# A message-passing layer and an attention layer on one core: first-layer steps in another order, two more score slots, another way to the row maximum

## The chip, the cores and the metric

One core of a Trainium2 chip runs the whole kernel. The metric is the device time of one execution in microseconds (us), the median of three runs. The core has five engines with a queue each: PE (matrix multiply, into PSUM banks), DVE (vector), ACT (scalar and activation), POOL (general purpose) and SP, which here only starts DMAs. Each engine works through its own list in order; they meet at semaphores.

## The reference

Input is `x` (4096 rows of 256), a symmetric boolean matrix `adj` (4096 x 4096, true diagonal, about one entry in 128 true) and the weights.

```
h = relu(layernorm(x))
idx = top_k(adj, 16)                      # per row: its first 16 true columns; if there are fewer, the first false ones
x = x + relu((h + mean(h[idx])) @ W1 + b1) @ W2 + b2
h = relu(layernorm(x))
q, k, v = h @ Wq.T, h @ Wk.T, h @ Wv.T
s = where(adj.T, q @ k.T, -1e30)
x = x + where(adj.T, softmax(s), 0) @ v
```

## The kernel before

**First layer.** The 4096 rows of `adj` are 32 tiles of 128 rows; four tiles are a chunk of 512. A tile is loaded (`load_nat`) into one of three buffers. On DVE `scan` counts the true entries along each row in pairs, `fill` marks false columns where a row has too few, and `cut_rows` clears what is past the sixteenth, with a mask that ACT makes in `over`; then it adds 16 on the diagonal. SP stores the tile to DRAM and loads it back in four pieces (`move`), so that `transpose_rows` (four DVE transposes) can lay it out with the neighbours on the partitions. `cum`, the counts, has two slots: `scan(n)` waits until tile n-2 is cut. ACT turns the transposed bytes into fp16 in 16 `select` steps a chunk, through a ring of four; PE multiplies them with the normalised rows (`gather_tile`, 32 steps of four matmuls a chunk).

The chunk before it is finished in the same iteration: ACT copies the gathered sums (`mlp_in`, line 665), PE does the first product (`mlp_up`, line 792) and after four `mlp_relu` the second (`mlp_down`, line 804), DVE adds the residual and takes the statistics (`add_rows`, lines 466 to 477), then `ln2_std`, `ln2_scale`, `ln2_rows`, `ln2_low` on POOL, two PE transposes (line 817) with `copy_h2t`, and the value rows (`values_of` on PE, `value_high` on ACT, `value_low` on DVE). The order on each engine is written out by hand (lines 527 to 608 for DVE, 681 to 757 for ACT, 851 to 876 for PE, 294 to 318 for SP). In the chunk's iteration DVE's list has, from its first tile f: `fill(f)`, `scan(f+1)`, `cut_rows(f)`, `fill(f+1)`, `scan(f+2)`, `transpose_rows(f)`, `cut_rows(f+1)`, `add_rows`, and so on; `add_rows` waits for `mlp_done`.

**Second layer.** Eight chunks of 512 columns. A chunk needs 32 score tiles of 128 x 512. For each, PE makes the scores of the next chunk (`scores`, line 1260, six matmuls) and the values product of this one (`values`, lines 1275 to 1279, twelve matmuls, four tiles later); DVE masks (`mask`, line 1047), subtracts the maximum (`shift`, line 1085), keeps a running maximum (`running_max`, line 1059) and makes the low half of the weights (`low`, line 1094); ACT does the exponential (line 1182) and the high half (line 1188). There are 32 score slots in SBUF; a slot is written again once `shift` has read it. At the end of a chunk PE transposes the running maxima, DVE reduces them (line 1063), applies a floor (line 1066) and lays them on four diagonals (line 1071), PE spreads them with four products with ones (line 1294), and DVE copies them to SBUF (line 1078). PE does the query product (`t_product`) into the bank that the maxima use; ACT and DVE split it into `t_next`, and `move_t` (line 1025) copies it to `t_q` when the scores of the chunk before are done.

Of the kernel before, what the change touches and what calls it, by code (L numbers as in the profile page):

```python
# [43 lines left out]
TR_H2_AT = [16, 19]  # L44
VALUES_AT = [24, 27]
# [5 lines left out]
ST_RING, X_RING, QK_RING = 8, 8, 2  # L51
NAT_RING, BLK_RING = 3, 2
# [107 lines left out]
def layer0(nc, mem, x, adj, w1, b1, w2, b2, wq, wk, wv, x2_dram, rows_dram):  # L160
# [20 lines left out]
    nat = [mem.adj_pair[:, 0, :], mem.adj_pair[:, 1, :], nat_2]  # L181
# [72 lines left out]
    def sync(sp):  # L254
        def load_nat(n):

            if n >= NAT_RING:
                sp.wait_ge(blk_moved[(n - NAT_RING) % BLK_RING], MOVED * ((n - NAT_RING) // BLK_RING + 1))
            sp.dma_start(nat[n % NAT_RING], adj[n * P:(n + 1) * P, :]).then_inc(nat_loaded[n % NAT_RING], 16)

        def move(n):

            sp.wait_ge(rows_ready, n + 1)
            sp.dma_start(rows_dram[n * P:(n + 1) * P, :], nat[n % NAT_RING]).then_inc(rows_stored, 16)
            if n >= BLK_RING:
# [30 lines left out]
        for half in range(2):  # L296
# [4 lines left out]
            if half == 0:  # L301
                load_nat(2)
        for dst, src in ((wq_sb, wq), (wk_sb, wk), (wv_sb, wv)):
# [7 lines left out]
        for c in range(NC):  # L311
            for t in range(TC):
                if c + 1 < NC:
                    step(TC * (c + 1) + t)
                if t == 1:
# [14 lines left out]
    def pool(pool):  # L330
# [24 lines left out]
        def h_low(w):  # L355

            k = slice(4 * w, 4 * (w + 1))
            pool.wait_ge(h_hi_done, w + 1)
# [3 lines left out]
        for w in range(NW):  # L362
            h_low(w)
# [7 lines left out]
    def vector(dve):  # L371
# [51 lines left out]

        def h_high(w):
            dve.wait_ge(h_relu, 4 * (w + 1))
            nc.vector.tensor_copy(h_j[:, 4 * w:4 * (w + 1), 0, :], x_all[:, 4 * w:4 * (w + 1), :]).then_inc(h_hi_done, 1)
# [99 lines left out]

        dve.wait_ge(consts, 2)
# [5 lines left out]
        scan(1)  # L533
        cut_rows(0)
        fill(1)
        ln1.begin(0)
        ln1_stats(0)
        cut_rows(1)
        scan(2)
        transpose_rows(0)  # L540
        fill(2)
        ln1_var(ln1_stats(1))
        cut_rows(2)
        ln1_scale()
        transpose_rows(1)
        scan(3)
        fill(3)
        transpose_rows(2)
        cut_rows(3)
        h_high(0)  # L550
        h_high(1)
        transpose_rows(3)
        h_high(2)
        scan(4)
        for c in range(NC):
            first = TC * (c + 1)
            if c == 0:
                h_high(3)
                fill(first)
                scan(first + 1)  # L560
                h_high(4)
                cut_rows(first)
                fill(first + 1)
                setup_max()
                h_high(5)
                scan(first + 2)
                h_high(6)
                transpose_rows(first)
                cut_rows(first + 1)
                h_high(7)  # L570
                fill(first + 2)
                setup_scale()
                scan(first + 3)
                transpose_rows(first + 1)
                cut_rows(first + 2)
                fill(first + 3)
                setup_split()
                transpose_rows(first + 2)
                cut_rows(first + 3)
                scan(first + 4)  # L580
                transpose_rows(first + 3)
            elif c + 1 < NC:
                fill(first)
                scan(first + 1)
                cut_rows(first)
                fill(first + 1)
                scan(first + 2)
                transpose_rows(first)
                cut_rows(first + 1)
                add_rows(c - 1)  # L590
                fill(first + 2)
                transpose_rows(first + 1)
                ln2_scale(c - 1)
                scan(first + 3)
                cut_rows(first + 2)
                fill(first + 3)
                transpose_rows(first + 2)
                cut_rows(first + 3)
                if c + 2 < NC:
                    scan(first + 4)  # L600
                transpose_rows(first + 3)
                for half in range(2):
                    value_low(c - 1, half, v_ps[half])
# [11 lines left out]
    def scalar(act):  # L615
# [68 lines left out]
        over(2)  # L684
# [3 lines left out]
        for w in range(3):  # L688
            h_rows(w)
            if w == 1:  # L690
                over(3)
# [7 lines left out]
        select(0, 0)  # L699
        select(0, 1)  # L700
        h_rows(4)
        select(0, 2)
        select(0, 3)
        over(TC)
        h_rows(5)
        select(0, 4)
        select(0, 5)
        h_rows(6)
        over(TC + 1)
        select(0, 6)  # L710
        select(0, 7)
        h_rows(7)
        for m in range(8, 12):
            select(0, m)
        over(TC + 2)
        for m in range(12, GROUPS):
            select(0, m)
        over(TC + 3)
# [3 lines left out]
        for c in range(1, NC):  # L722
            more = c + 1 < NC
            first = TC * (c + 1)
            mlp_in(c - 1)
            mlp_relu(c - 1, range(0, 2))
            if more:
                over(first)
            mlp_relu(c - 1, range(2, HB))
            select(c, 4)  # L730
            if more:
                over(first + 1)
# [3 lines left out]
            select(c, 7)  # L736
            select(c, 8)
            ln2_rows(c - 1)
            select(c, 9)
            if more:  # L740
                over(first + 2)
            select(c, 10)
            copy_h2t(c - 1, 0)
            select(c, 11)
            select(c, 12)
            copy_h2t(c - 1, 1)
            select(c, 13)
            if more:
                over(first + 3)
            select(c, 14)  # L750
            select(c, 15)
            for half in range(2):
                value_high(c - 1, half, v_ps[half])
            if more:
                for m in range(4):
                    select(c + 1, m)
# [136 lines left out]
def layer1(nc, mem, adj, x2_dram, out):  # L893
# [6 lines left out]
    s_all = Cut(mem.big)([KT, CH], F32)  # L900

    cut = Cut(mem.small)
    t_q = cut([DH, 2, CH], F16)
    t_next = cut([DH, 2, CH], F16)
# [6 lines left out]
    max_b = cut([CH], F32)  # L911
    assert cut.at <= mem.SMALL
    cut = Cut(mem.adj_pair[:, :, :].rearrange("p s n -> p (s n)"))
# [9 lines left out]
    m_ps = [mem.banks[:, i, :] for i in (6, 7)]  # L923
# [5 lines left out]
    t_done, t_rounded, t_split, t_copied, t_moved = sem("t_done"), sem("t_rounded"), sem("t_split"), sem("t_copied"), sem("t_moved")  # L929
    max_tr, max_red, max_dg, max_bc, max_ready = sem("max_tr"), sem("max_red"), sem("max_dg"), sem("max_bc"), sem("max_ready")  # L930
    shifted, exped, p_hi_done, p_lo_done, pv_done = sem("shifted"), sem("exped"), sem("p_hi_done"), sem("p_lo_done"), sem("pv_done")
    rs_chain, rs_ready, o_ready = sem("rs_chain"), sem("rs_ready"), sem("o_ready")
    last_ready = sem("last_ready")
# [6 lines left out]
    T_AT = [1, 7]  # L940
    FLIP_AT = [4 * n - 3 for n in range(1, LOADS)]
    NEXT_FLIP_AT = 29

    def is0(c, n=0):
        return isinstance(c, int) and c <= n

    def sync(sp, finish):
        def load_adj(c, n, slot):

            if isinstance(c, int) and (c == 0 or c == 1 and n < 2):  # L950
                if c == 1 or n >= 2:
                    sp.wait_ge(first_flipped, c * LOADS + n - 1)
            else:
                sp.wait_ge(flipped, (c - 1) * LOADS + n - 1)
            sp.dma_start(adj_m[:, slot, :, :], adj[bass.ds(n * (KL * P), KL * P), bass.ds(c * CH, CH)]
                         .rearrange("(k p) q -> p k q", p=P)).then_inc(adj_loaded[slot], 16)

        def load_chunk(c):
            for m in range(0, LOADS // 2):
                load_adj(c, m * 2, 0)  # L960
                load_adj(c, m * 2 + 1, 1)

        def load_x2(c):
            if not is0(c):
                sp.wait_ge(out_ready, TC * c)
            sp.dma_start(x2_in[:, :, :], x2_dram[bass.ds(c * CH, CH), :].rearrange("(t p) m -> p t m", p=P))\
                .then_inc(x2_loaded, 16)

        def store(c):
            sp.wait_ge(out_ready, TC * (c + 1))  # L970
            sp.dma_start(out[bass.ds(c * CH, CH), :].rearrange("(t p) m -> p t m", p=P), o_out[:, :, :])\
# [4 lines left out]
        for n in range(LOADS):  # L976
            load_adj(0, n, n % 2)
# [5 lines left out]
        for n in range(LOADS):  # L983
            load_adj(1, n, n % 2)
        for c in range(2, NC):
            load_chunk(c)
            store(c - 2)
            load_x2(c - 1)
# [8 lines left out]
    def pool(pool):  # L997
        nc.gpsimd.memset(exp_bias[:, :], math.log(P_SCALE)).then_inc(bias_set, 1)

        def add_x2(c):  # L1000
            pool.wait_ge(x2_loaded, 16 * (c + 1))
            if not is0(c):
# [4 lines left out]

        add_x2(0)
        for c in range(1, NC - 1):
            add_x2(c)  # L1010

    def vector(dve, finish):
        rs_seq = Chain(dve, rs_chain, 1)

        def split_t(c, h):

            dve.wait_ge(t_rounded, DH * c + h + 1)
            nc.vector.tensor_tensor(t_next[:, h, 1, :], t_32[:, :], t_next[:, h, 0, :], ALU.subtract)\
                .then_inc(t_split, 1)

        def move_t(c):
            dve.wait_ge(t_split, DH * (c + 1))
            if not is0(c):
                dve.wait_ge(qk_done, KT * c)
            nc.vector.tensor_copy(t_q[:, :, :, :], t_next[:, :, :, :]).then_inc(t_moved, 1)

        def flip(c, n):

            dve.wait_ge(adj_loaded[n % 2], 16 * (LOADS // 2 * c + n // 2 + 1))
            if not (is0(c) and n < 2):  # L1030
                dve.wait_ge(masked, KT * c + KL * (n - 1))
# [331 lines left out]
```

## Time and profile before

| | us |
|---|---|
| median of three runs | 1375.54 (1375.27 to 1377.69) |
| the profiled execution | 1374.49 |
| its span, first to last instruction | 1372.7 |
| PE busy | 1131.2 (82%) |
| DVE busy | 1010.5 (74%) |
| ACT busy | 773.4 (56%) |
| POOL busy | 105.6 (8%) |

Times inside the trace count from the first instruction. The first layer takes roughly the first 600 us, the second the rest. A busy time counts an instruction's whole way through its pipeline, and neighbours overlap: the distance from one start to the next is often shorter than a duration. A chain of waits is followed back from the end, from each piece to what released it; "issue" there is time in which an engine waited for nothing that shows.

### The profile page before, as it was taken

How to read it: one execution, taken by the hardware profiler on the slowest of the kernel's cores; microseconds unless marked ns; L12 is line 12 of the kernel's file. 1: busy time of each engine (PE TensorE's matmuls, PEld its weight loads, DVE VectorE, ACT ScalarE, POOL GpSimd, SP SyncE). 2: the span in 40 equal slices, each digit the busy share in tenths (PEclk: the TensorE clock that was granted, in tenths of full speed). 3: DMA queues.
4: the chain of work that ended last, by engine and by line, in shares of the span. 5: the costliest groups of instructions: out<-in, count | busy, mean ns of one | idle time of the engine just before them, and what ended most of it. 6: DMA issues, size and time to landing. Idle time of an engine off the chain costs nothing.

```text
span 1372.7 us, 17748 instructions
## 1 busy us (share of the span) xinstructions
PE 1131.2 (82%) x6546; PEld 685.3 (50%) x6546; DVE 1010.5 (74%) x1685; ACT 773.4 (56%) x947; POOL 105.6 (8%) x89
## 2 busy tenths in 40 slices
PE   0172868686868686899899999999999999999988
PEld 0021434343434343454466666566665675666676
DVE  6686454646464654118899899898998998989977
ACT  1462454545454545452287576775875757757667
POOL 0142010101010201010000100100001001000000
PEclk9686888888889888899999999999999999999999
DMA  9414142424242414101110010010110100101110
GB/s 237 153 47 145 55 144 71 147 68 145 70 145 70 153 62 138 47 0 52 49 31 24 24 55 24 24 55 16 32 54 20 59 24 24 55 17 32 39 32 16
DMA packets 81769, 91.07 MB, mean 66 GB/s; under 512 B 5393, under 2 KB 72210, under 8 KB 81682
## 3 DMA queue, kind: packets, MB, share of 16 engines
q1 hardware_dynamic: 81682, 89.94, 21.3%
q8 instruction: 51, 0.84, 0.3%
q14 instruction: 36, 0.29, 0.1%
HBM read 64.75 MB, written 25.17 MB: 66 GB/s over the span
## 4 chain that ended last, share of the span: by engine, by line
PE 56%; DMA 14%; DVE 11%; ACT 8%; issue 6%; SPq 4%; POOL 0%; DVEq 0%; ACTq 0%
PE banks L1260 22%; PE banks L1275 8%; PE banks L1279 8%; PE banks L1277 8%; DMA small<-rows_scratch 5%; DMA rows_scratch<-adj_pair 4%; PE banks L792 4%; DVE big L419 3%; SPq L269 3%; ACT small L630 2%; DMA adj_pair<-in_adj 2%; PE banks L778 2%; ACT small L619 2%; DMA rows_scratch<-small 2%; DVE adj_pair L403 2%
## 5 line engine op out<-in xcount | busy, mean ns | idle before, releaser
L1260 PE MATMUL banks<-small,h2t 128*128 128x512 f16 x1536 | 372.1, 382 | 24.1 <-DVE big L1047 21.5
L778 PE MATMUL banks<-small,big 128*128 128x512 f16 x1024 | 254.5, 407 | 95.9 <-ACT small L630 95.9
L1182 ACT ACTIVATE small<-small,exp_bias,exp_scale 128x512 f32<-128x512 f32 x256 | 206.6, 807 | 185.3 <-DVE small L1085 184.7
L1275 PE MATMUL banks<-v_hi,small 128*128 128x257 f16 x1024 | 282.5, 276 | 4.8 <-ACT rows_c L1203 4.8
L1279 PE MATMUL banks<-v_hi,small 128*128 128x257 f16 x1024 | 281.9, 275 | 0.0
L1277 PE MATMUL banks<-v_lo,small 128*128 128x256 f16 x1024 | 281.6, 275 | 0.0
L1260 PEld LDWEIGHTS banks<-small,h2t 128*128 128x128 f16 x1536 | 148.8, 98 | 170.8 <-DVE big L1047 33.3
L778 PEld LDWEIGHTS banks<-small,big 128*128 128x128 f16 x1024 | 103.9, 103 | 230.9 <-issue 88.8
L1047 DVE SCALAR_TENSOR_TENSOR big<-adj_pair,banks 128x512 f32<-128x512 uint8 x256 | 175.0, 684 | 27.3 <-PE banks L1260 13.1
L630 ACT ACTIVATE small<-big 128x1024 f16<-128x1024 uint8 x128 | 129.0, 1046 | 104.3 <-DVE big L419 52.7
L1094 DVE TENSOR_TENSOR small<-small 128x512 f16<-128x512 f32 x256 | 178.2, 696 | 11.6 <-ACT small L1188 9.5
L1085 DVE TENSOR_TENSOR small<-big,small 128x512 f32<-128x512 f32 x256 | 174.3, 684 | 0.3
L1059 DVE TENSOR_TENSOR small<-small,big 128x512 f32<-128x512 f32 x248 | 174.1, 702 | 0.5
L1188 ACT ACTIVATE small<-small 128x512 f16<-128x512 f32 x256 | 161.3, 630 | 8.2
L382 DVE TENSOR_TENSOR_SCAN small<-adj_pair 128x2048 f16<-128x2048 uint8 x22 | 97.2, 4419 | 50.7 <-DMA adj_pair<-in_adj 50.7
L419 DVE STREAM_TRANSPOSE big<-small 128x256 uint32<-128x256 uint32 x128 | 45.4, 411 | 107.6 <-DMA small<-rows_scratch 107.6
L1275 PEld LDWEIGHTS banks<-v_hi,small 128*128 128x128 f16 x1024 | 101.0, 99 | 41.1 <-issue 5.6
L1277 PEld LDWEIGHTS banks<-v_lo,small 128*128 128x128 f16 x1024 | 101.2, 99 | 34.2 <-issue 0.8
L1279 PEld LDWEIGHTS banks<-v_hi,small 128*128 128x128 f16 x1024 | 101.1, 99 | 13.5
L1195 ACT ACTIVATE adj_pair<-adj_pair 128x2048 uint8<-128x2048 uint8 x56 | 106.0, 1893 | 0.0
L619 ACT ACTIVATE small<-small,keep_col 128x2048 bf16<-128x2048 f16 x32 | 63.7, 1992 | 49.8 <-DVE need L389 49.8
L792 PE MATMUL banks<-small 128*128 128x512 f32 x128 | 73.7, 740 | 13.5 <-ACT small L665 13.5
(118 smaller groups left out, 754.3 us busy)
## 6 DMA issues: line engine op xcount, KB each, us to landing
small<-rows_scratch SPq DMA_DIRECT2D x128, 128.0 KB, 2.9
adj_pair<-in_adj SPq DMA_DIRECT2D x64, 256.0 KB, 2.8
adj_pair<-in_adj SPq DMA_DIRECT2D x22, 512.0 KB, 4.1
rows_scratch<-adj_pair SPq DMA_DIRECT2D x22, 512.0 KB, 2.6
small<-in_adj SPq DMA_DIRECT2D x10, 512.0 KB, 4.4
rows_scratch<-small SPq DMA_DIRECT2D x10, 512.0 KB, 2.6
h2t<-in_x SPq DMA_DIRECT2D x8, 512.0 KB, 14.2
rows_a<-in_x SPq DMA_DIRECT2D x8, 512.0 KB, 7.0
```

Of the source, the lines that this page charges most:

```text
L630: nc.scalar.activation(st[:, at:at + 2, :], adj_t[c % 2][:, m // 2, :, b:b + 2].rearrange("p i b -> p b i"), ACT.Copy)\
L778: last = nc.tensor.matmul(res_ps[c % 2][:, h, :], h_j[:, k, s, h * P:(h + 1) * P], st[:, k % ST_RING, :], start=(k == 0 and s == 0), stop= ...
L1047: nc.vector.scalar_tensor_tensor(s_all[:, k, :], not_adj[:, k // KL % 2, k % KL, :], NEG, qk_ps[k % QK_RING][:, :], ALU.mult, ALU.add).the ...
L1059: nc.vector.tensor_tensor(s_max[:, :], s_max[:, :], s_all[:, k, :], ALU.max).then_inc(maxed, 1)
L1085: nc.vector.tensor_tensor(p_32[:, k % X_RING, :], s_all[:, k, :], max_b[:, :], ALU.subtract)\
L1094: nc.vector.tensor_tensor(p_lo[:, slot, :], p_32[:, slot, :], p_hi[:, slot, :], ALU.subtract)\
L1182: nc.scalar.activation(p_32[:, slot, :], p_32[:, slot, :], ACT.Exp, bias=exp_bias[:, :], scale=exp_scale[:, :])\
L1188: nc.scalar.activation(p_hi[:, slot, :], p_32[:, slot, :], ACT.Copy)\
L1260: last = nc.tensor.matmul(qk_ps[k % QK_RING][:, :], h2t[:, h, s, k * P:(k + 1) * P], t_q[:, h, u, :], start=(n == 0), stop=(n == 5))
L1275: nc.tensor.matmul(pv_ps[t][:, 0:D + 1], p_hi[:, slot, q], v_hi[:, k, 0:D + 1], start=(k == 0), stop=False)
L1277: nc.tensor.matmul(pv_ps[t][:, 0:D], p_hi[:, slot, q], v_lo[:, k, :], start=False, stop=False, skip_group_check=True)
L1279: last = nc.tensor.matmul(pv_ps[t][:, 0:D + 1], p_lo[:, slot, q], v_hi[:, k, 0:D + 1], start=False, stop=(k == KT - 1))
```

## The change

First layer: a fourth tile buffer, in the memory of the last eight rows of `v_lo`; a tile buffer is loaded again once its store has landed (before: once it had been read back); SP starts the next load ahead of the read back. DVE goes through the tiles in steps: cut tile n, transpose tile n-1, scan and fill tile n+2; `add_rows` stands after two such steps, `value_low` moves to the next iteration's start. The four `over` of an iteration stand on ACT behind the four `mlp_relu`, behind `select` 4, behind `ln2_rows` and `select` 8, and behind the second `copy_h2t`; a `value_high` stands behind `select` 15 and the other behind the first two `select` of the next chunk; the PE transposes and value rows move by two or three gather steps, and the high half of the normalised rows is made by POOL (before: DVE). Second layer: 34 score slots; the floor is applied to the first running maximum; one instruction makes the four diagonals, one product spreads them; `shift` reads the maximum from its PSUM bank; the query product has a bank of its own and two buffers, so `move_t` goes; the next chunk's first two scores and masks come before and between the maximum's steps; in the last chunk DVE makes four of the 32 high halves; `evacuate` stands after the second exponential (before: the first).

```diff
-NAT_RING, BLK_RING = 3, 2
+NAT_RING, BLK_RING = 4, 2
-TR_H2_AT = [16, 19]
-VALUES_AT = [24, 27]
+TR_H2_AT = [19, 22]
+VALUES_AT = [26, 29]
 # SP
         def load_nat(n):
             if n >= NAT_RING:
-                sp.wait_ge(blk_moved[(n - NAT_RING) % BLK_RING], MOVED * ((n - NAT_RING) // BLK_RING + 1))
+                sp.wait_ge(rows_stored, 16 * (n - NAT_RING + 1))
...
         def step(n):
-            move(n)
-            if 0 <= n - 1 and n - 1 + NAT_RING < TILES:
+            store_rows(n)
+            if n >= 1 and n - 1 + NAT_RING < TILES:
                 load_nat(n - 1 + NAT_RING)
+            load_blk(n)
 # POOL
+        def h_halves(w):
...
+            pool.wait_ge(h_relu, 4 * (w + 1))
+            nc.gpsimd.tensor_copy(h_j[:, k, 0, :], x_all[:, k, :]).then_inc(h_hi_done, 1)
 # DVE, first layer
+        def step(n, cut=True):
+            if cut and n < TILES:
+                cut_rows(n)
+            transpose_rows(n - 1)
+            if n + 2 < TILES:
+                scan(n + 2)
+                fill(n + 2)
...
+        for c in range(1, NC):
             first = TC * (c + 1)
+            if c >= 2:
+                for half in range(2):
+                    value_low(c - 2, half, v_ps[half])
+            if c + 1 < NC:
+                step(first + 1)
+                step(first + 2)
+                add_rows(c - 1)
                 cut_rows(first + 3)
                 ln2_scale(c - 1)
+                step(first + 3, cut=False)
+                step(first + 4)
 # ACT, first layer, one iteration
             mlp_in(c - 1)
+            mlp_relu(c - 1)
+            over_if(first + 3)
             select(c, 4)
+            over_if(first + 4)
...
+            over_if(first + 5)
...
+            over_if(first + 6)
             select(c, 14)
             select(c, 15)
+            value_high(c - 1, 0, v_ps[0])
...
+            value_high(c - 1, 1, v_ps[1])
...
 # second layer
+    max_ps, t_ps = mem.banks[:, 6, :], mem.banks[:, 7, :]
+    def s_slot(c, k):
+        at = (KT * c + k) % S_RING
+        return s_most[:, at, :] if at < KT else s_more[:, at - KT, :]
...
-            nc.vector.tensor_tensor(p_32[:, k % X_RING, :], s_all[:, k, :], max_b[:, :], ALU.subtract)\
+            nc.vector.tensor_tensor(p_32[:, k % X_RING, :], s_slot(c, k), max_ps[:, :], ALU.subtract)\
 # PE, second layer, end of a chunk
+                values(c, KT - LAG)
+            if end:
+                transpose_max(c + 1)
+            if after:
+                scores(c + 2, 0)
+            if end:
+                spread_max(c + 1)
+            if start:
+                values(c, KT - LAG + 1)
+            if after:
+                scores(c + 2, 1)
+            if start:
+                values(c, KT - LAG + 2)
+                values(c, KT - LAG + 3)
+            if c + 3 < NC:
+                t_product(c + 3, 0)
```

## Rows read from the trace of the kernel before

**Rows 1.** Busy time by engine, one chunk of the first layer: us, clock, DMA
```profile
core 0: us, PE busy (x) PEld busy (x) DVE busy (x) ACT busy (x) POOL busy (x), PEclk, DMA share, GB/s
211.00:279.00 68.00, 50.84 (x216) 26.20 (x216) 36.77 (x59) 33.03 (x36) 6.78 (x5) 0.85 0.34 108
```

**Rows 2.** Chain of waits, one chunk of the first layer: start, us, what
```profile
375.42 1.40 DVE big L419 x4
...
378.27 2.62 DMA rows_scratch<-adj_pair
...
386.16 1.42 DVE big L419 x4
...
407.00 2.61 DMA rows_scratch<-small
...
414.07 1.44 DVE big L419 x4
...
443.22 1.40 DVE big L419 x4
```

**Rows 3.** Timeline of DVE, the same chunk: start, us, line, operation
```profile
376.74 1.18 DVE L403 TENSOR_TENSOR adj_pair<-adj_pair,small 128x2048 uint16<-128x2048 uint16 x1
...
378.16 1.22 DVE L466 TENSOR_TENSOR rows_b<-banks,rows_a 128x1024 f32<-128x1024 f32 x1
...
381.35 0.14 DVE L389 TENSOR_SCALAR need<-small 128x1 f32<-128x1 f16 x1
...
415.42 1.25 DVE L489 SCALAR_TENSOR_TENSOR v_lo<-banks,v_hi 128x512 f16<-128x512 f32 x2
416.60 0.13 DVE L389 TENSOR_SCALAR need<-small 128x1 f32<-128x1 f16 x1
...
417.14 4.42 DVE L382 TENSOR_TENSOR_SCAN small<-adj_pair 128x2048 f16<-128x2048 uint8 x1
```

**Rows 4.** Timeline of ACT, the same chunk
```profile
415.53 3.89 ACT L630 ACTIVATE small<-big 128x1024 f16<-128x1024 uint8 x4 [3.95 <-DVE big L419]
...
426.86 1.99 ACT L619 ACTIVATE small<-small,keep_col 128x2048 bf16<-128x2048 f16 x1
```

**Rows 5.** Line 665, eight times: ns min/median/max, first and last start
```profile
L665 ACT ACTIVATE small<-banks x8: 999/1002/1024, 142.7 to 603.9; 128x1024 f32<-128x1024 f32 x8
```

**Rows 6.** Chain of waits, the first layer's last chunk and beyond
```profile
555.12 0.92 ACT small L665
...
556.08 9.70 PE banks L792 x16
...
566.65 7.14 PE banks L804 x32
573.79 6.92 PE banks L778 x32
...
603.83 1.29 PE banks L1247 x6
605.12 6.95 PE banks L792 x16
```

**Rows 7.** Waits of PE, one second-layer period (1043 to 1134): total, times, longest
```profile
PE banks L1260 <- DVE big L1047: 3.0, 2, 2.7
```

**Rows 8.** Chain of waits, the first tile's transposes
```profile
38.09 1.43 DVE big L419 x4
```

**Rows 9.** Timeline of POOL, 60 to 80 us
```profile
67.93 6.17 POOL L359 TENSOR_TENSOR big<-h2t,big 128x1024 f16<-128x1024 f32 x1 [4.08 <-DVE big L426]
```

**Rows 10.** Timeline of DVE, 60 to 80 us
```profile
72.10 2.55 DVE L426 CAST big<-h2t 128x1024 f16<-128x1024 f32 x1
```

**Rows 11.** Timeline of PE, the second layer's first maximum
```profile
674.41 2.74 PE L1260 MATMUL banks<-small,h2t 128*128 128x512 f16 x6 [2.58 <-DVE small L1025]
...
688.04 1.47 PE L1260 MATMUL banks<-small,h2t 128*128 128x512 f16 x6 [0.93 <-DVE big L1047]
```

**Rows 12.** Page, groups of instructions: busy us, mean ns, idle before
```profile
L1047 DVE SCALAR_TENSOR_TENSOR big<-adj_pair,banks 128x512 f32<-128x512 uint8 x256 | 175.0, 684 | 27.3 <-PE banks L1260 13.1
...
L1085 DVE TENSOR_TENSOR small<-big,small 128x512 f32<-128x512 f32 x256 | 174.3, 684 | 0.3
```

More of the change, by code:

```diff
@@ L687, in scalar @@
         act.wait_ge(h_scaled, 1)
[L688 to L691, printed above, removed]
+        h_rows(0)
+        h_rows(1)
+        over(2)
+        h_rows(2)
+        over(3)
         act.wait_ge(a_done, 1)
@@ L898, in layer1 @@
     KL = 4
-    s_all = Cut(mem.big)([KT, CH], F32)
     cut = Cut(mem.small)
-    t_q = cut([DH, 2, CH], F16)
-    t_next = cut([DH, 2, CH], F16)
+    t_q = [cut([DH, 2, CH], F16) for _ in range(2)]
     p_32 = cut([X_RING, CH], F32)
@@ L983, in sync @@
         for n in range(LOADS):
[L984 removed]
+            load_adj(1, n)
         for c in range(2, NC):
[L986 to L988 removed]
+            for n in range(LOADS):
+                load_adj(c, n)
+                if n == 3:
+                    store(c - 2)
+                    load_x2(c - 1)
         store(NC - 2)
@@ L1116, in last_rows @@
                                                ALU.mult, ALU.add).then_inc(last_ready, 1)
-        def chunk(c, first=False, more=True, more2=True):
-            for k in range(AHEAD):
-                shift(c, k)
-            for k in range(KT):
-                if more:
-                    mask(c + 1, k)
-                if k + AHEAD < KT:
-                    shift(c, k + AHEAD)
-                if more:
-                    running_max(c + 1, k)
-                low(c, k)
-                if not first and k == 0:
-                    sums(c - 1)
-                if more2 and k - 2 in T_AT:
-                    split_t(c + 2, T_AT.index(k - 2))
-            if more2:
-                move_t(c + 2)
-            if more:
-                maxima(c + 1)
-                copy_max(c + 1)
         ln2_stats, ln2_scale, last_low = finish
@@ L1150, in vector @@
                 running_max(0, k - 1)
-            if k - 2 in T_AT:
-                split_t(1, T_AT.index(k - 2))
+            if k - 2 in FIRST_T_AT:
+                split_t(1, FIRST_T_AT.index(k - 2))
             if k in VAL_LOW_AT:
                 last_low(VAL_LOW_AT.index(k), val_ps[VAL_LOW_AT.index(k)])
-        move_t(1)
         running_max(0, KT - 1)
-        maxima(0)
-        copy_max(0)
-        chunk(0, first=True)
-        for c in range(1, NC - 2):
-            chunk(c)
-        chunk(NC - 2, more2=False)
-        chunk(NC - 1, more=False, more2=False)
+        for c in range(NC):
+            more = c + 1 < NC
+            maxima(c)
+            if more:
+                mask(c + 1, 0)
+            for k in range(AHEAD):
+                shift(c, k)
+            if more:
+                running_max(c + 1, 0)
+                mask(c + 1, 1)
+            for k in range(KT):
+                if more and k >= 2:
+                    mask(c + 1, k)
+                if k + AHEAD < KT:
+                    shift(c, k + AHEAD)
+                if more and k >= 1:
+                    running_max(c + 1, k)
+                low(c, k)
+                if k == 0 and c > 0:
+                    sums(c - 1)
+                if k in T_SPLIT_AT and c + 2 < NC:
+                    split_t(c + 2, T_SPLIT_AT.index(k))
         sums(NC - 1)
```

386 lines of the change are left out of this document (156 added, 230 removed).

## The prediction

> **What bounds the kernel now.** I read the page's 40 slices first: until about 600 us every engine is half idle in a rhythm of two slices, after that PE is nearly full. So the two layers were read apart.
>
> *First layer.* A chunk's window has 68 us, of which no engine fills its own: DVE 36.8, ACT 33.0, DMA a third; PE's 50.8 counts overlapping matmuls twice [rows 1]. The chain of waits tells why: from one chunk's transposes to the next chunk's, 375.42 to 443.22, 67.8 us pass, and the chain goes tile after tile through DRAM: a store starts at 378.27 and the tile's transposes at 386.16, the next at 407.00 and 414.07 [rows 2]. Such a trip, R below, is 7.1 to 7.9 us, and mask, cut and trips stand in series, partly also behind the two products of the chunk before. `mlp_in` runs eight times between 142.7 and 603.9 us [rows 5]. The reader sees latency, no full engine.
>
> One iteration lacks the trips: in the last, all tiles are there. From 555.12 to 603.83 is 48.7 us [rows 6], one chunk of pure gather, products and normalisation on PE and ACT.
>
> *Second layer.* PE is the bound; it waits 3.0 us in a period of 91 us, for DVE's mask after a maximum [rows 7].
>
> **The change, part by part: first layer.** Durations of one tile on DVE, from starts and one duration [rows 2, 3]: cut with the diagonal 378.16 - 376.74 = 1.42, transposes 376.74 - 375.42 = 1.32, scan 4.42, fill 417.14 - 416.60 = 0.54: together 7.7. In the new order tile n's trip starts after cut n and is needed after transposes n-1, scan, fill and cut n+1, so 7.7 us later. In general tile n is cut 7.7 us after the transposes of tile n-2 could start: two tiles take R + 7.7. With R of 7.1 to 7.9 the trip is hidden to within 0.2 us a tile. The loads have four buffers and are asked for a step and a half ahead, so scan waits for none. That is the gain; now what is late next.
>
> Let M be the end of `mlp_down` of one chunk. From 573.79, the end of the second product, to 603.83 PE did the 30 gather steps left, the PE transposes and the value rows: 30.0 us [rows 6]. The matmul count is the same after. ACT's tail there is new: the last `select`s stand behind an `over` that waits for the scan of tile f+6, and the second `value_high` and two `select` of the next chunk now come between PE's value rows and `mlp_in`: 0.6 + 2 x 0.97 (3.89 / 4) [rows 4], of which some 0.8 lies beside PE's last group of eight matmuls (half of 6.92 / 4). I take 1.7. Then `mlp_in` 1.0 [rows 5], `mlp_up` 9.70 at 556 us or 6.95 at 605 us, where PE had not stood still before, one gather step 0.87 (566.65 - 556.08 - 9.70), `mlp_down` 7.14 [rows 6]. Period: 30.0 + 1.7 + 1.0 + 6.95 + 0.87 + 7.14 = 47.7, or 50.4 with the slower first product. I take 48.5, beside the 48.7 above.
>
> Does DVE fit in it? After M: `add_rows` 381.35 - 378.16 = 3.2 [rows 3], cut 1.4, `ln2_scale` taken as 0.9 (six small ones at the 0.14 to 0.18 of their kind), twice transposes, scan and fill 12.6, one cut 1.4, and collisions with POOL (below) of 4: M + 23.5. Then `value_low` waits for the second `value_high`, on ACT at M + 29.4: the whole lead is lost there, and DVE continues at M + 30.6 (a pair takes 416.60 - 415.42 = 1.2) with two steps, 15.4: M + 46.0, against the next `add_rows` at M + 47.7. It fits with 1.7 to spare; each us that R is over 7.9 costs about one us a chunk after that. ACT has 33 us of work [rows 1]; `over` takes 1.99 [rows 4] and is asked for at least 6 us before the cut that needs it. SP: the next load goes ahead of the read back and shares its engines, but these are at a third [rows 1], or one half at 48.5 us a chunk. `load_blk` waits for transposes that are done a step earlier; `finish_rows` waits for `add_rows` with nothing behind it but a store that waits for the same.
>
> *Start.* The first `transpose_rows` was at 38.1 [rows 8]; one load more stands ahead of its store: 40. The second trip follows in series, 46.5; the other six tiles take 7.7 each, 46.2, and the setup of the weight products some 5 between: 98. Then transposes 1.3, scan 4.4, need 0.2, `over` 2.0 and four `select` 3.9: `mlp_in` at 110. Here stands the move to POOL. DVE loses eight casts; POOL gets eight copies beside its eight subtractions. No row shows such a copy. The nearest is the subtraction of the same 1024 elements: it started at 67.93 and lasted 6.17, through DVE's scan, to 74.10; the cast that DVE had started at 72.10 lasted 2.55 [rows 9, 10]. So POOL's real work was 2.0 us after the scan, and one stood still while the other ran. A copy is between 0 and 2.0; sixteen collisions cost DVE between 0 and 32 us. I take 13, somewhat under the middle, since DVE waits for the first two trips anyway: `mlp_in` first at 123 in place of 142.7.
>
> The Trainium skill (SBUF — State Buffer, "Who interferes with whom") goes further: VectorE and GpSimd share a port pair, and whoever issues first holds it for its whole instruction. By that each of the sixteen could block, and the start would end 19 us later, the total at 1230.
>
> The last `mlp_in` is then at 123 + 7 x 48.5 - 1 (no next chunk's `select`) = 461.5 in place of 603.9: 142.4 us saved.
>
> **Second layer.** `move_t`, the floor on the reduced maxima, three of four diagonals, and the copy of the maximum go; the next chunk's first two scores and masks fill the hole. After the transposes DVE needs a reduction and a diagonal of 0.7 each, 1.4, and PE has six matmuls, 1.3, beside it: some 0.4 stays of the 3.0 [rows 7]. Six inner periods and the last give 7 x 2.6 = 18. The first boundary held more: PE stood 2.58 behind `move_t`, and 0.93 before the last score [rows 11]; with floor, diagonals and copy I take 4, between 2.6 and 6. `evacuate` a step later delays the first values product of a chunk only if ACT is late; three scores and a query product, 5.2 us, stand ahead of it. DVE making four high halves in the last chunk frees ACT, which is not last there once PE starts late: nothing. `shift` reads PSUM in place of SBUF: `mask`, which reads PSUM, and `shift`, which reads SBUF, both take 684 ns [rows 12]. Taken at 0, at most 0.1 x 32 = 3 us of DVE a chunk, with 6 spare.
>
> The Trainium skill (Perfetto Trace Analysis, "Optimizing Scalar/DVE Operations") puts DVE's access overhead at about 60 ns on SBUF and 125 on PSUM; that would be 65 x 32 = 2.1 us a chunk, 17 in all were DVE the bound. The two equal rows speak against it.
>
> **The sum.** 1374.5 (profiled execution) - 142.4 - 18 - 4 = 1210; the median stands 1.05 above that execution: **1211 us**.
>
> **Rivals.**
> *A, the trip grows:* the load ahead of the read back, and POOL, make R 12. DVE's two steps take R + 7.7 = 19.7 and end at M + 50.3, the period is 52; six start tiles cost 2.2 more each: 7 x 3.5 + 13 = 38 more, **1249**. For: the read back is queued behind half a megabyte more. Against: DMA at a third [rows 1].
> *B, the clock stays low:* the clock averaged 0.85 in a chunk [rows 1], as PE stopped often. If it stays there, 30.0 becomes 35.3, and the products 9.7, 1.0 and 8.4: period 57, **1270**. Against: less stopping.
> *C, no stagger:* two of a chunk's four tiles still stand behind `add_rows`; if the products and the tiles keep alternating, the period stays 68, and only the second layer gains: **1353**.
> *D, slower:* the queue on SP chains the trips: `load_blk(n)` waits for transposes n-2, and store, load and read back of neighbours queue up. A chunk takes 2 (R + 7.7); it decides from R = 28, where the period reaches 72 and eats the second layer's gain. At R = 30: 122 + 7 x 75.4 = 650 for the last `mlp_in`, **1400**. Against: R of 7.9 at most here.
>
> **How the numbers follow.** Forecast 0.72, A 0.14, B 0.06, C 0.05, D 0.03. The forecast's own range is 1192 (period 47, no collisions) to 1232 (all collisions). With A and most of B: 1192 to 1264. Within 0.2% cannot be told from no change: 0.01; slower 0.03; faster 0.96.
>
> **What would show it.** After: eight `mlp_in` from about 123 to 461, 48.5 apart; the chain in the first layer mostly on PE, hardly a trip on it; DVE's longest idle before `value_low`, behind `value_high`; the clock above 0.9 in a chunk. PE's wait per second-layer period under 1 us, periods of 88.5 in place of 91. Wrong if the chain still goes through DRAM tile by tile (A, C, D), if PE's first-layer clock is 0.85 (B), or if DVE's scans stand behind POOL far into the third chunk.

## The result, and the profile after

The changed kernel takes 1206.53 us (median of four runs, 1205.27 to 1206.86), the kernel before 1375.74 (1375.27 to 1377.69) on the same chip: a ratio of 0.8766, 95% interval 0.8751 to 0.8781. The forecast was 1211, its range 1192 to 1264. The profiled execution has a span of 1204.8 us, 167.9 less than before.

The page of the kernel after, busy time and granted clock in 40 slices (tenths):

```profile
PE 1087.4 (90%) x6498; PEld 668.3 (55%) x6498; DVE 1000.9 (83%) x1633; ACT 772.3 (64%) x943; POOL 127.6 (11%) x97
...
PE   0146899999999999989999999999999999999988
...
PEclk9998899999999999999999999999999999999999
```

DVE and ACT are as busy as before to within 10 us, PE's busy time shrank by 44 us, at the higher clock and with 48 fewer matmuls, and POOL has 22 us more. PE is nearly full from slice 6 on; the rhythm of two slices is gone. The next answers stand beside [rows 1] and [rows 5]: busy time by engine in one first-layer chunk (us, clock, DMA share, GB/s), and `mlp_in`, now line 651 (ns min/median/max, first and last start).

```profile
176.00:223.50 47.50, 45.59 (x216) 24.64 (x216) 38.24 (x60) 33.37 (x37) 7.68 (x5) 1.00 0.50 155
```

```profile
L651 ACT ACTIVATE small<-banks x8: 1000/1005/1024, 125.6 to 458.3; 128x1024 f32<-128x1024 f32 x8
```

A chunk takes 47.5 us in place of 68 with the same 216 matmul records, at a clock of 1.00 (2.4 GHz) in place of 0.85. The first `mlp_in` moved from 142.7 to 125.6, the last from 603.9 to 458.3. That splits the 167.9 us: 17.1 at the start, 461.2 - 332.7 = 128.5 in the seven chunks between, and 22.3 behind the last `mlp_in`. Of these 22.3, counted from one reduction of the maximum on DVE to the next, 2.2 lie ahead of the first, 19.1 between the first and the eighth, and 1.0 behind it. Of the seven chunks four take 47.5 us; the first takes 50.3, since its first product lasted 9.92 us in place of 7.13, at a mean clock of 0.71, and the last two, which have no tile left to scan, take 46.6 and 45.7.

The chain of waits in one chunk of the kernel after (start us, us, what), beside [rows 2]:

```profile
192.18 1.24 DVE rows_b L470
...
195.38 1.24 DVE v_lo L411
...
197.72 1.42 DVE big L427 x4
199.14 4.32 DVE small L390
...
203.67 2.00 ACT small L605
205.67 0.96 ACT small L616
...
206.67 1.90 PE banks L768 x8
...
223.45 1.01 ACT small L651
```

No trip through DRAM stands on it, here or in any other chunk from 125 to 460 us. From the second product's end at 192.18 the chain runs for 14.5 us over DVE and ACT (`add_rows`, cut, transposes, scan, `over`, `select`), then over PE. But being on the chain costs PE little: beside these rows it worked through gather steps that were ready. What the waits cost it stands in the timeline of PE, in brackets (idle before, releaser); the first row is the first chunk's slow product:

```profile
126.76 9.92 PE L782 MATMUL banks<-small 128*128 128x512 f32 x16 [1.95 <-ACT small L651]
...
177.00 7.13 PE L782 MATMUL banks<-small 128*128 128x512 f32 x16 [1.20 <-ACT small L651]
...
206.67 1.90 PE L768 MATMUL banks<-small,big 128*128 128x512 f16 x8 [0.72 <-ACT small L616]
```

Both stops of the chunk at 177 us are behind ACT: 1.20, of which `mlp_in` itself takes 1.01, and 0.72 of 47.5 us.

The timeline of DVE in the same chunk, its idle times of over 0.6 us, beside [rows 3]:

```profile
192.18 1.23 DVE L470 TENSOR_TENSOR rows_b<-banks,rows_a 128x1024 f32<-128x1024 f32 x1 [2.04 <-PE banks L794]
...
218.23 0.69 DVE L493 SCALAR_TENSOR_TENSOR v_lo<-banks,v_hi 128x512 f16<-128x512 f32 x1 [3.95 <-ACT v_hi L644]
221.39 0.69 DVE L493 SCALAR_TENSOR_TENSOR v_lo<-banks,v_hi 128x512 f16<-128x512 f32 x1 [2.46 <-ACT v_hi L644]
...
232.66 1.43 DVE L427 STREAM_TRANSPOSE big<-small 128x256 uint32<-128x256 uint32 x4 [1.34 <-DMA small<-rows_scratch]
...
239.69 1.22 DVE L470 TENSOR_TENSOR rows_b<-banks,rows_a 128x1024 f32<-128x1024 f32 x1 [0.62 <-PE banks L794]
```

The lead is lost before `value_low`, as forecast. DVE reaches one `add_rows` 2.04 us early and the next, behind a trip that shows by 1.34 us, 0.62 us early: about 2 us of room in either chunk.

Second layer: PE's waits in one period, 802 to 891 us (total, times, longest), beside [rows 7]; and the page's groups of `mask` and `shift`, beside [rows 12]:

```profile
PE banks L1230 <- DVE big L1037: 0.4, 2, 0.2
...
PE banks L1263 <- DVE small L1058: 0.2, 1, 0.2
```

```profile
L1037 DVE SCALAR_TENSOR_TENSOR big<-adj_pair,banks 128x512 f32<-128x512 uint8 x242 | 165.2, 683 | 27.3 <-PE banks L1230 18.0
...
L1066 DVE TENSOR_TENSOR small<-big,banks 128x512 f32<-128x512 f32 x242 | 163.6, 679 | 4.1 <-PE banks L1263 4.0
```

From one reduction of the maximum to the next the inner five periods are 88.78 to 88.79 us, before 90.98 to 92.04: 2.8 less on average; the first is 1.3 less, the last 3.7.

Not all of that is PE's wait. Busy time by engine (columns as above) in two stretches before and one after:

```profile
861.00:952.00 91.00, 88.33 (x593) 58.52 (x591) 84.29 (x142) 62.87 (x80) 4.04 (x4) 0.98 0.12 36
952.00:1043.00 91.00, 87.99 (x603) 58.55 (x601) 84.67 (x143) 62.88 (x80) 4.05 (x4) 1.00 0.12 36
...
802.30:891.00 88.70, 88.09 (x595) 57.97 (x594) 82.81 (x138) 62.89 (x82) 4.05 (x4) 1.00 0.12 36
```

Before, the two inner periods with a clock of 1.00 take 90.98 us, and the three with 0.98, in which PE ran a short stretch at 1.2 GHz just behind its wait of 2.7 us, take 92.03 to 92.04; the wait is as long in all five. After, all five are at 1.00. So at the same clock a period is 2.2 us shorter, and the other 0.6 of the average is clock.

### The profile page after: what moved, and what is told of

Same layout as the page of the kernel before. It is cut to its first block, busy times and chain, and to the rows that moved or that the text cites. A ratio compares the mean times of both kernels' runs of the same rounds, so it can differ in the third digit from the quotient of the medians.

```text
span 1204.8 us, 17331 instructions
## 1 busy us (share of the span) xinstructions
PE 1087.4 (90%) x6498; PEld 668.3 (55%) x6498; DVE 1000.9 (83%) x1633; ACT 772.3 (64%) x943; POOL 127.6 (11%) x97
## 4 chain that ended last, share of the span: by engine, by line
PE 77%; DVE 16%; issue 3%; ACT 2%; DMA 2%; SPq 0%; DVEq 0%; ACTq 0%
PE banks L1230 25%; PE banks L768 10%; PE banks L1245 9%; PE banks L1249 9%; PE banks L1247 9%; DVE small L390 5%; PE banks L782 5%; PE banks L794 5%; DMA h2t<-in_x 2%; PE banks L820 2%; PE banks L1217 2%; DVE big L427 1%; DVE small L1049 1%; ACT small L605 1%; DVE v_lo L411 1%
## 5 line engine op out<-in xcount | busy, mean ns | idle before, releaser
L768 PE MATMUL banks<-small,big 128*128 128x512 f16 x1024 | 234.2, 385 | 54.8 <-ACT small L616 54.8
L768 PEld LDWEIGHTS banks<-small,big 128*128 128x128 f16 x1024 | 99.7, 99 | 176.1 <-issue 53.4
L1037 DVE SCALAR_TENSOR_TENSOR big<-adj_pair,banks 128x512 f32<-128x512 uint8 x242 | 165.2, 683 | 27.3 <-PE banks L1230 18.0
L1080 DVE TENSOR_TENSOR small<-small 128x512 f16<-128x512 f32 x256 | 181.4, 709 | 2.5 <-ACT small L1166 1.9
L1066 DVE TENSOR_TENSOR small<-big,banks 128x512 f32<-128x512 f32 x242 | 163.6, 679 | 4.1 <-PE banks L1263 4.0
L1049 DVE TENSOR_TENSOR small<-small,big 128x512 f32<-128x512 f32 x235 | 162.1, 690 | 0.5
L1006 POOL TENSOR_TENSOR rows_b<-rows_c,rows_a 128x256 f32<-128x256 f32 x28 | 28.0, 1028 | 634.0 <-ACT rows_c L1181 634.0
L390 DVE TENSOR_TENSOR_SCAN small<-adj_pair 128x2048 f16<-128x2048 uint8 x16 | 70.2, 4388 | 4.4 <-DMA adj_pair<-in_adj 4.4
L782 PE MATMUL banks<-small 128*128 128x512 f32 x128 | 59.8, 623 | 9.1 <-ACT small L651 9.1
```

The lines of the kernel that those rows point to most:

```text
L390: nc.vector.tensor_tensor_scan(cum[:, n % 2, :], pairs[:, :, 0], pairs[:, :, 1], 0.0, ALU.add, ALU.add).then_inc(scanned, 1)
L768: last = nc.tensor.matmul(res_ps[c % 2][:, h, :], h_j[:, k, s, h * P:(h + 1) * P], st[:, k % ST_RING, :], start=(k == 0 and s == 0), stop= ...
L1037: nc.vector.scalar_tensor_tensor(s_slot(c, k), not_adj[:, k // KL % 2, k % KL, :], NEG, qk_ps[k % QK_RING][:, :], ALU.mult, ALU.add).then_ ...
L1049: nc.vector.tensor_tensor(s_max[:, :], s_max[:, :], s_slot(c, k), ALU.max).then_inc(maxed, 1)
L1066: nc.vector.tensor_tensor(p_32[:, k % X_RING, :], s_slot(c, k), max_ps[:, :], ALU.subtract)\
L1080: nc.vector.tensor_tensor(p_lo[:, slot, :], p_32[:, slot, :], p_hi[:, slot, :], ALU.subtract)\
```

## The experiments

Each edit is to the kernel after unless said otherwise. Times are medians of four or five runs. One chip ran the kernel before at 1370.96 us (`reload_first`, `dve_high`, `extra_store`, `act_tail`); ratios of these four are compared only with each other.

**The two layers alone.** `l0_only` has the first layer of after and the second of before; `l1_only` the other way round.

> The first layer of the changed kernel with the second layer of the kernel before. Theory (the two layers' gains are apart): 1206.5 plus the 22 us that the second layer gained, 1229. Rival (part of the second layer's gain comes from the first layer ending in another way, or the other way round): off from 1229 by more than 4.

> The first layer of the kernel before with the second layer of the changed one. Theory: 1375.7 less 22, 1353, and the two gains add up to the whole. Rival: the second layer alone gains under 15, since part needs the other first layer.

1228.72 us (ratio 0.8924, 0.8907 to 0.8941) and 1352.29 (0.9823, 0.9804 to 0.9841), before at 1376.86: savings of 148.1 and 24.6, in sum 172.7, where both together save 169.2. The layers add up to within 3.5 us (by the spans of the profiled executions 146.2 + 20.8 against 167.9, within 1), and rival C's 1353 is what the second layer alone gives.

**Four buffers.** `nat3` gives the fourth back; a load then waits for the store of the tile three before.

```
-NAT_RING, BLK_RING = 4, 2
+NAT_RING, BLK_RING = 3, 2
...
-        load_nat(3)
```

> Three tile buffers in place of four, all else as changed. A tile is then asked for when the tile of the same step has been cut, and its scan is wanted 1.4 us after that; a load lands after 4.4 to 6. Theory (the fourth buffer carries a large part, since the order asks for tiles two steps ahead): each scan waits 3 to 4.6 us, the period grows by some 10 and the start by 20: 1280 (1250 to 1300). Rival (the order alone carries the gain, loads find slack): under 1215.

1277.84 us (0.9279, 0.9257 to 0.9301): 71 more. The timeline of DVE, three scans of one chunk:

```profile
264.19 4.42 DVE L389 TENSOR_TENSOR_SCAN small<-adj_pair 128x2048 f16<-128x2048 uint8 x1 [5.76 <-DMA adj_pair<-in_adj]
...
276.09 4.42 DVE L389 TENSOR_TENSOR_SCAN small<-small 128x2048 f16<-128x2048 uint8 x1 [4.00 <-DMA small<-in_adj]
...
291.92 4.53 DVE L389 TENSOR_TENSOR_SCAN small<-adj_pair 128x2048 f16<-128x2048 uint8 x1 [3.83 <-DMA adj_pair<-in_adj]
```

Each of the 21 scans between the first and the last `mlp_in` now waits 2.7 to 5.8 us for its tile, 83.3 us in all; `mlp_in` goes from 141.7 to 532.8, and in the five chunks with scans, 56.7 to 62.2 us each, the clock falls to 0.89 to 0.94. The read back shows only once, by 5.0 us: it is the loads that need the fourth buffer, not the trips, and without it less than 60% of the saving is left. These five chunks are still 7 to 14 us shorter than the same five of the kernel before, which has three buffers too: so much the new order on the engines and the earlier reload give by themselves. No run has the old order with four buffers, or takes the order and the earlier reload apart.

**The cover of the trip.** `tr_first` transposes tile n-1 ahead of the cut of tile n, so that a trip has less behind it.

```
         def step(n, cut=True):
+            transpose_rows(n - 1)
             if cut and n < TILES:
                 cut_rows(n)
-            transpose_rows(n - 1)
```

> In a step DVE transposes tile n-1 before it cuts tile n, so that a tile's trip through DRAM has only a scan and a fill (5.0 us) beside it in place of 7.7. Theory (the trip of 7.1 to 7.4 us is hidden because one more tile lies in between): each step is some 2.3 us longer; two steps ahead of add_rows cost 4.6, of which 2.0 fall into DVE's idle time there; six tiles at the start cost 13: 7 x 2.6 + 13 = 31, so 1238. Rival (the trips are off the chain by far and the gain came from ACT's order and the buffers): 1207.

1213.32 us (0.8806, 0.8785 to 0.8827): 6.8 more, a miss by 25. `mlp_in` goes from 131.9 to 466.1: 6.3 us are lost at the start, where DVE now waits for three read backs, 6.8 us in sum, and 1.5 in all seven chunks. The timeline of DVE tells why:

```profile
238.50 1.42 DVE L427 STREAM_TRANSPOSE big<-small 128x256 uint32<-128x256 uint32 x4 [2.70 <-DMA small<-rows_scratch]
...
260.59 1.42 DVE L427 STREAM_TRANSPOSE big<-small 128x256 uint32<-128x256 uint32 x4 [0.38 <-DMA small<-rows_scratch]
...
272.61 0.69 DVE L493 SCALAR_TENSOR_TENSOR v_lo<-banks,v_hi 128x512 f16<-128x512 f32 x1 [3.95 <-ACT v_hi L644]
275.51 0.69 DVE L493 SCALAR_TENSOR_TENSOR v_lo<-banks,v_hi 128x512 f16<-128x512 f32 x1 [2.21 <-ACT v_hi L644]
```

Behind `value_low` two trips of a chunk were expected to be uncovered. One is, by 2.70 us here, and the 2 us of room ahead of `add_rows` take most of it; the other starts ahead of `value_low` and is over when its wait ends. The trips ahead of `value_low` show by 0.38 at most, and could show by more: the steps there have 3.95 + 2.46 = 6.4 us of room in the kernel after.

**More traffic.** `extra_store` writes each tile a second time to other DRAM (512 KB), queued between its store and the next load.

```
...
+            if n > 0:
+                sp.wait_ge(idle_stored, 16 * n)
+            sp.dma_start(idle_dram[n * P:(n + 1) * P, :], nat[n % NAT_RING]).then_inc(idle_stored, 16)
...
```

> Each tile is stored a second time, to a scratch that nobody reads, ahead of the next load and the read back: half a megabyte more on the way of the trip. Theory (two tiles take the trip plus 7.7, and DVE has 2 us to spare in a period): the trip grows by 2.6 to some 10, two steps by 2.4 to 5, so 0.5 to 3 a period and 8 to 16 at the start: 1222 (1212 to 1240). Rival (the trips of neighbours queue up behind one another): over 1250. Other rival (the trip does not matter): 1207.

1208.83 us (1206.66 to 1210.08): 2.3 more than the kernel after, on another chip, and a miss. Busy time in one chunk (columns as above), and SP's issues for one tile (start, us):

```profile
176.00:223.50 47.50, 45.58 (x218) 24.62 (x217) 38.35 (x58) 33.38 (x35) 7.69 (x5) 1.00 0.64 199
```

```profile
200.17 0.34 SPq L268 DMA_DIRECT2D rows_scratch<-v_lo  x1
200.55 0.43 SPq L271 DMA_DIRECT2D idle_scratch<-v_lo  x1
201.08 0.66 SPq L263 DMA_DIRECT2D small<-in_adj  x1
203.09 1.88 SPq L279 DMA_DIRECT2D small<-rows_scratch  x4
```

The DMA share rises from 0.50 to 0.64, but the read back is asked for 2.92 us after the store as before (2.95), and its pieces land in 4.3 us in place of 3.0: the trip grew by about 1.4 us only. The period stays at 47.5, and the start takes 3.2 longer. This is rival A's mechanism in a small dose; A's trip of 12 us was not reached in any run.

**The read back first.** `reload_first` puts `load_blk` ahead of the next load on SP.

```
             store_rows(n)
+            load_blk(n)
             if n >= 1 and n - 1 + NAT_RING < TILES:
                 load_nat(n - 1 + NAT_RING)
-            load_blk(n)
```

> SP reads a tile back first and starts the next tile's load behind it, as before; all else as changed. Theory (trip and load both have slack with four buffers): no change, 1206.5 within 3. Rival (the load ahead of the read back makes the trip longer and costs time): faster by 4 or more. Other rival (the later load is late for its scan): slower by 5 or more.

1205.73 us (1204.61 to 1207.66); `mlp_in` from 126.7 to 458.1. The order on SP that rival A feared costs nothing.

**The high half.** `dve_high` gives the eight copies of the high half back to DVE.

```
...
+        def h_high(w):
+            dve.wait_ge(h_relu, 4 * (w + 1))
+            nc.vector.tensor_copy(h_j[:, 4 * w:4 * (w + 1), 0, :], x_all[:, 4 * w:4 * (w + 1), :]).then_inc(h_hi_done, 1)
...
```

> DVE makes the high half of the normalised rows again, POOL only the low half. In the changed kernel's start DVE's small instructions and scans lasted 15 us longer in all than their usual time while POOL worked. Theory (half of these collisions go, 7.5, and eight casts of 0.67 come, 5.4): about 2 faster, 1204.5 (1200 to 1211). Rival (each POOL instruction holds DVE for its whole 2.0): 16 less 5.4, 10 faster, 1196. Other rival (the move to POOL paid): slower by 5 or more.

1207.02 us (1206.84 to 1211.12), not to be told by the time from `reload_first` and `extra_store` on the same chip. In its trace `mlp_in` starts 4.3 us later:

```profile
L661 ACT ACTIVATE small<-banks x8: 1002/1006/1024, 129.9 to 462.7; 128x1024 f32<-128x1024 f32 x8
```

But the traced execution is the slowest of the four, 1211.12 us; the other three took 1206.84 to 1207.06, so most of these 4.3 us belong to that execution and not to the edit. The move to POOL is neither the loss nor the gain that the two rivals say, to within the 2 or 3 us that these times can tell.

**ACT's order.** PE's two stops in a chunk are behind ACT. `act_tail` moves one `over` behind `select` 11 and `mlp_in` ahead of the next chunk's fourth `select`.

```
...
             mlp_in(c - 1)
+            select(c, 3)
             mlp_relu(c - 1)
...
-            over_if(first + 5)
             select(c, 9)
...
             select(c, 11)
+            over_if(first + 5)
...
-                select(c + 1, 3)
...
```

> Two moves on ACT in the first layer: the mask of tile f+5 is made behind select 11 in place of behind select 8, and mlp_in stands ahead of the last select of the next chunk. Theory (in the changed kernel PE loses 0.7 us a chunk behind select 9, which waits for that mask, and 1.0 behind mlp_in, which stands behind a select): 1.7 x 7 = 12 less, 1195. Rival (another wait takes their place, the copies of the transposed rows or DVE): 1202 or more.

1196.16 us (0.8731, 0.8706 to 0.8756), 10 less than `reload_first` on the same chip. PE's timeline in one chunk:

```profile
221.58 7.13 PE L782 MATMUL banks<-small 128*128 128x512 f32 x16 [0.25 <-ACT small L651]
...
267.53 7.13 PE L782 MATMUL banks<-small 128*128 128x512 f32 x16 [0.25 <-ACT small L651]
```

0.25 us is all that PE waits in a chunk; the chunk takes 45.9 us.

**Is PE then the bound?** The chain of waits of `act_tail` passes through a trip (store at 221.59, transposes at 230.84). The expectation below speaks of one trip per chunk; in the trace this is the only one on the chain between 120 and 460 us. `tail_reload` is `act_tail` with the read back first.

> The earlier ACT order (`over` of tile f+5 behind `select` 11, `mlp_in` ahead of the last `select`) together with the read back ahead of the next load. With the first edit alone PE stood still for only 0.25 us in a chunk of 45.9 us, before the first product, while the chain of waits of that kernel still goes through one tile's trip per chunk (store at 221.59, transposes at 230.84). Theory: PE is now the bound of the first layer's middle, and a shorter trip changes nothing there: 1196 us, within 3 us of the kernel with the first edit alone (1196.2). Rival: the one trip per chunk on the chain sets the period; the read back starts about 1 us earlier, so seven chunks end 1 us sooner each: 1189 us.

1195.56 us (0.8686, 0.8663 to 0.8709; before at 1375.42), 0.6 under `act_tail`. The two ran on chips whose times before differ by 4.5 us, so the traces are the better comparison: from the first to the last `mlp_in` 323.9 us pass, in `act_tail` 323.5. PE is the bound of the first layer's middle, and the trip on that chain cost nothing. Both versions beat the kernel before and the kernel after.

**Second layer, three parts undone.** `slots32` takes the two slots away, so the next chunk's first mask stands behind the first two `shift`; `max_long` brings back the floor on the reduced maxima, the four diagonals, the four spreads and the copy to SBUF; `high_act` lets ACT make all high halves of the last chunk.

```
# slots32
-ST_RING, X_RING, QK_RING, S_RING = 8, 8, 2, 34
+ST_RING, X_RING, QK_RING, S_RING = 8, 8, 2, 32
...
# max_long
+            nc.vector.tensor_single_scalar(max_col[:, :], max_col[:, :], NEG_FLOOR, ALU.max).then_inc(max_red, 1)
...
+            nc.vector.tensor_copy(max_b[:, :], max_ps[:, :]).then_inc(max_ready, 1)
...
# high_act
-    VECTOR_HIGH_AT = [6, 14, 22, 30]
+    VECTOR_HIGH_AT = []
```

> Second layer with 32 score slots: the next chunk's first two masks come behind this chunk's first two shifts, all else as changed. Theory (what removed PE's wait is the order on PE, where the next two scores, three values products and the query product lie between the maximum and the scores that need these masks): no change, 1206.5 within 2. Rival (the two slots carry it): 2.2 us a period, 15 in all, 1222.

> Second layer with the long way to the maximum: floor on the reduced maxima, four diagonals, four products, and a copy to SBUF that shift reads; slots, order and query buffers as changed. Some 1.5 us more on DVE and PE at each of eight boundaries. Theory (only what lies ahead of the four products delays PE, about 0.5 a boundary): 1210.5. Rival (the whole way is on the chain): 12 more, 1218.5.

> ACT makes all 32 high halves of the last chunk. Theory (in the last chunk PE ends 5 us after DVE's last instruction, ACT has time to spare): 1206.5. Rival (ACT is the last there): 4 x 0.54 = 2.2 more, 1208.7.

1207.49 us (0.8768, 0.8755 to 0.8780), 1212.92 (0.8811, 0.8798 to 0.8824) and 1206.03 (0.8759, 0.8747 to 0.8771). The slots and the high halves carry nothing. The long way costs 6.4 us, nearer to the 4 of the first theory than to the rival's 12. PE's waits in one period of `max_long`, 802 to 893 us:

```profile
PE banks L1242 <- DVE big L1039: 0.9, 2, 0.7
...
PE banks L1276 <- DVE small L1063: 0.6, 1, 0.6
```

1.5 in place of 0.6 us: its inner periods are 0.95 us longer (89.74 against 88.79 on average), at a clock of 1.00 in both. That is 0.95 of the 2.2 us that a period lost at the same clock. The other 1.2 must lie in what these three leave in place, the two query buffers without `move_t` and the new order of scores and masks; these weren't tried one by one.

## Why the prediction was right, step by step

- **Period.** Forecast 47.7 by its terms, 48.5 taken, 47.5 measured. From the second product to `mlp_in` it was to be 30.0 + 1.7 = 31.7: 223.45 - 192.18 = 31.3. Of that ACT's tail is 0.9, half of the 1.7: 0.72 at a place that the prediction did not name, before the gather step behind `select` 9, and 0.14 between PE's last gather step and `mlp_in` (1.20 less the 1.06 from the start of `mlp_in` to that of the product). PE's own work there took 30.4 in place of 30.0. The first product took 7.13 in six of the seven chunks, at a clock of 1.00; the 0.8 a chunk added for the slow one, 5.6 us in sum, came true only in the first chunk, with 2.8.
- **A reading that was wrong.** PE's 50.8 us of [rows 1] do not count overlapping matmuls twice: after, the busy 45.59 and the two stops, 1.92, add up to the chunk's 47.51. So before, PE was at work for three quarters of a chunk, at a clock of 0.85, and stood still for 17 us. That no engine was full holds.
- **DVE's room.** M + 23.5 before `value_low`: 22.1 (218.23 - 3.95 - 192.18). The second `value_low` at M + 29.4: 29.2. A slack of 1.7 before `add_rows`: 2.0. A longer R was to cost a chunk about one us each behind that slack. The runs do not contradict it: 1.4 us more in `extra_store` stays within the slack and costs nothing, and in `tr_first` an uncovered trip of 2.1 to 2.8 us a chunk lengthens the four middle chunks by 0.3 to 0.8. The two runs' own forecasts missed by expecting two such trips, and a trip longer by 2.6 and more.
- **Trips hidden.** Between 125 and 460 us DVE waited for a read back twice, 6.3 us in sum, where R was to be hidden to within 0.2 us a tile. What `nat3` adds is that the scans, too, go without waiting only because of the fourth buffer, which the prediction passed over in one sentence.
- **Start.** 123 forecast, 125.6 measured. The first transposes came at 43.53, not 40, and while POOL worked, between 44 and 92 us, DVE's instructions lasted 14.5 us longer in sum than they take in a quiet chunk; 13 was taken between 0 and 32 and not worked out, so that it came this close is luck. The rest of the start was some 2.4 us shorter than forecast. The Trainium skill (SBUF — State Buffer, "Who interferes with whom") says that whoever issues first holds the shared ports for its whole instruction; taken at its worst, sixteen times, that would have had the start end 19 us later than forecast. It ended 2.6 later: the rows agree that one engine stands still for the other, but in some of the meetings that was POOL, whose subtraction lasted 6.31 and 6.12 us in place of 2.12.
- **Second layer.** 22 forecast, 22.3 measured: 2.2 + 1.3 = 3.5 up to the second maximum (4 forecast), 2.8 for each of the five inner periods (2.6), and 3.7 + 1.0 for the last period and the end (5.2 for two boundaries). The 2.6 was a wait that goes; of the 2.8 only 2.2 is that, and 0.6 the clock, which the prediction did not count here. That these make up for each other is luck. High halves at nothing: shown by `high_act`. `shift` from PSUM at nothing: 679 ns, where it took 684 from SBUF before [rows 12] and 686 in `max_long`. By an estimate from the figures of the Trainium skill (Perfetto Trace Analysis, "Optimizing Scalar/DVE Operations"), 125 less 60, it would be 65 ns more; these runs show none on 128x512 elements.
- **What would show it.** `mlp_in` from 125.6 to 458.3 (123 to 461), clock 1.00 (over 0.9), PE's waits 0.6 a period (under 1), periods 88.8 (88.5), DVE's longest idle before `value_low`, and no trip on the first-layer chain: all as said. That chain is mostly on PE, but it spends 14.5 of 47.5 us on DVE and ACT behind the second product, which the prediction's sum of PE's work has no term for and did not need, since PE worked beside it.
- **Rivals.** A: `reload_first` and `extra_store` show that neither the load ahead of the read back nor a DMA share of 0.64 costs a chunk anything. B: the clock is 1.00 from the second chunk on. C: `l1_only` measures its 1352.29, `l0_only` rules it out. D: no sign.

The forecast was 4.5 us too long: 3.2 in the first layer (142.4 forecast, 145.6 measured), 0.3 in the second, and about 1 outside the span, where the median lay 3.0 above the profiled span before and lies 1.7 above it now. The 3.2 is a sum of two misses that go opposite ways, the start 2.6 too early and the seven chunks 5.8 too long. The ends of the forecast's own range don't follow from its terms: period 47 without collisions would be 1187.5, not 1192, and all collisions 1230, not 1232; the measured time is far from either.

## What to carry to other kernels

When no engine is full and the chain of waits walks through DRAM tile by tile, take the one iteration that lacks the trips as the forecast of the period, then lay each engine's list against it: here that iteration took 48.7 us, its terms gave 47.7, and 47.5 was measured. A buffer is part of such a change, not a detail: with one less the loads came onto the chain. And an engine on the chain of waits isn't yet a cost; read how long the full engine stands still, and who released it: here 1.9 us a chunk behind ACT, worth 10 us by two moved instructions.

## What the runs showed of the hardware that was not expected

POOL's copy of 1024 elements a partition from fp32 to fp16 has no row before; after, the timeline of POOL shows it from 1.03 us up, and the subtraction between 2.12 and 6.31 (beside [rows 9]):

```profile
50.77 1.03 POOL L365 CAST big<-h2t 128x1024 f16<-128x1024 f32 x1
51.89 2.13 POOL L367 TENSOR_TENSOR big<-h2t,big 128x1024 f16<-128x1024 f32 x1
54.13 1.87 POOL L365 CAST big<-h2t 128x1024 f16<-128x1024 f32 x1
56.08 6.31 POOL L367 TENSOR_TENSOR big<-h2t,big 128x1024 f16<-128x1024 f32 x1
```

Beside POOL's subtraction at 44.53 us DVE's cut of a tile took 2.88 us, where it takes 1.22 to 1.23 in a quiet chunk:

```profile
43.53 1.40 DVE L427 STREAM_TRANSPOSE big<-small 128x256 uint32<-128x256 uint32 x4
44.85 2.88 DVE L411 TENSOR_TENSOR small<-small 128x2048 uint16<-128x2048 uint16 x1
```

The transposes ahead of it kept the 1.40 of a quiet chunk, while POOL's first copy ran (40.89 to 44.44). Three more times they ran beside a subtraction, at 51.76, 69.29 and 85.20, and took 1.41 to 1.42, with the subtraction at 2.13 to 2.16: not every kind of DVE instruction is held up, or holds POOL up.
